# Reordering VectorE's work after the layer norm of the feed-forward part: receptance's mix ahead of level 0's scaling, first pair sums used ahead of level 1's scaling

### What is the reference?

```python
xa = _ln(x, ln1_w, ln1_b)
sx = concatenate([state[:, 1:2], xa[:, :-1]], axis=1) - xa
xxx = jnp.tanh((xa + sx * maa_x) @ maa_w1).reshape(b, l, 5, DM)
xxx = jnp.einsum('blfd,fde->blfe', xxx, maa_w2)
xk, xw, xv, xr, xg = ...                       # xa + sx * (maa_stack + xxx)
w = jnp.exp(-jnp.exp(time_decay + jnp.tanh(xw @ td_w1) @ td_w2))
r, k, v, g = xr @ Wr.T, xk @ Wk.T, xv @ Wv.T, silu(xg @ Wg.T)

def step(s, rkvw):                             # over all 512 positions
    r_t, k_t, v_t, w_t = rkvw
    a = k_t[..., :, None] * v_t[..., None, :]
    out = jnp.einsum('bhi,bhij->bhj', r_t, u * a + s)
    return (a + w_t[..., :, None] * s, out)
...
x1 = x + (groupnorm(out) * gn_w + gn_b) * g @ Wo.T
xc = _ln(x1, ln2_w, ln2_b)
sx2 = concatenate([state[:, 0:1], xc[:, :-1]], axis=1) - xc
xk2 = xc + sx2 * ffn_maa_k
xr2 = xc + sx2 * ffn_maa_r                     # receptance's mix
rr = jax.nn.sigmoid(xr2 @ Wfr.T)
kk = jnp.square(jax.nn.relu(xk2 @ Wfk.T))
return x1 + rr * (kk @ Wfv.T)
```

### Which lines change?

Behind the mix for Wfk (`toward` into MX[0]), VectorE's order was: scaling of level 0, scaling of level 1, use of pairs 0 and 1, receptance's mix (`toward` into MX[1]), use of pair 2. Now it is: receptance's mix, scaling of level 0, use of pair 0, scaling of level 1, use of pairs 1 and 2. From the scaling of level 2 on the order is as it was. No instruction is added or removed, and the other engines' programs are the same.

```diff
                 if nxt and ln != l:
                     start_history()
                 if nxt:
-                    scale_level(m, 0)
-                    scale_level(m, 1)
-                    first_pairs(m, ln, 0, 2)
                     dve.wait_ge(s["v_ready"], m + 1)
                 toward(XC, MX[1], l, V_FR, s["fr_in"])
                 if nxt:
-                    first_pairs(m, ln, 2, 3)
+                    scale_level(m, 0)
+                    first_pairs(m, ln, 0, 1)
+                    scale_level(m, 1)
+                    first_pairs(m, ln, 1, 3)
+                if nxt:
                     scale_level(m, 2)
                     first_pairs(m, ln, 3, 4)
                     scale_level(m, 3)
```

### What does the profiler show before the change?

How to read it: one execution, slowest core, us unless ns; L and a number is a source line. 1 busy time by engine, 2 the same in 40 slices (tenths; PEclk the granted TensorE clock), 3 DMA queues, 4 the chain that set the end, 5 groups by cost and what they waited for, 6 DMA issues and landing times.

```text
span 909.2 us, 15508 instructions
## 1 busy us (share of the span) xinstructions
PE 866.3 (95%) x6064; PEld 608.8 (67%) x6064; DVE 685.1 (75%) x1170; ACT 314.2 (35%) x507; POOL 297.0 (33%) x195
## 2 busy tenths in 40 slices
PE   5998999999999999999999999999999999989988
PEld 4674787648774687747876487746877478754754
DVE  4449967888679867798778886798677985788562
ACT  2153223532442314433235324423144423343132
POOL 0436022732236222541227312352225412273000
PEclk9699999999999999999999999999999999999999
DMA  9400000000000003300010300000000000000000
GB/s 336 187 1 0 3 1 1 1 1 0 0 0 0 1 1 96 136 1 2 1 46 31 110 3 1 1 1 23 0 0 0 0 25 2 1 0 24 3 0 24
DMA packets 5077, 24.15 MB, mean 27 GB/s; under 512 B 608, under 2 KB 1248, under 8 KB 2848
## 3 DMA queue, kind: packets, MB, share of 16 engines
q1 hardware_dynamic: 5024, 23.41, 7.2%
HBM read 21.31 MB, written 2.10 MB: 26 GB/s over the span
## 4 chain that ended last, share of the span: by engine, by line
PE 75%; DVE 7%; issue 4%; POOL 2%; ACT 2%; DVEq 0%; POOLq 0%; ACTq 0%
PE PT L566 13%; PE PO L575 7%; PE EX L711 6%; PE EX L699 6%; PE PO L584 5%; PE PM L566 5%; PE PO L726 5%; PE PT L676 4%; PE PM L575 4%; PE PO L566 2%; POOL PR L300 2%; PE PO L840 2%; PE EX L649 2%; PE PM L634 2%; PE PO L797 2%
## 5 line engine op out<-in xcount | busy, mean ns | idle before, releaser
L274 POOL TENSOR_TENSOR MX<-MX,XA 128x1024 f32<-128x1024 f32 x32 | 72.0, 2270 | 267.9 <-DVE MX L1049 267.9
L306 POOL TENSOR_TENSOR PR<-RB,KB 128x512 f32<-128x512 f32 x80 | 102.8, 1303 | 57.9 <-DVE KB L1057 41.1
L699 PE MATMUL EX<-PR,CONST 64*64 64x512 f32 (+1 forms) x352 | 57.4, 574 | 14.0 <-issue 7.1
L1086 DVE TENSOR_TENSOR RB<-RB,WT 128x512 f32<-128x512 f32 x56 | 45.5, 813 | 31.0 <-ACT KB L420 19.4
L300 POOL TENSOR_TENSOR PR<-RB,KB 128x512 f32<-128x512 f32 x16 | 27.0, 1708 | 106.7 <-ACT RB L395 106.7
L566 PE MATMUL PT<-MX,Wg 128*128 128x256 f32 x256 | 60.9, 386 | 0.1
L566 PE MATMUL PT<-MX,Wk 128*128 128x256 f32 x256 | 60.0, 393 | 0.0
L419 ACT ACTIVATE RB<-RB 128x512 f32<-128x512 f32 x56 | 36.3, 648 | 64.7 <-DVE KB L1057 59.2
L566 PE MATMUL PT<-XC,Wv 128*128 128x256 f32 x256 | 58.6, 381 | 0.0
L575 PE MATMUL PO<-Wo,XM 128*128 128x512 f32 x128 | 57.1, 599 | 0.0
L306 POOL TENSOR_TENSOR XM<-RB,KB 128x512 f32<-128x512 f32 x40 | 51.1, 1294 | 16.8 <-PE EX L699 16.8
(11 more groups left out here) (195 smaller groups left out, 1824.1 us busy)
## 6 DMA issues: line engine op xcount, KB each, us to landing
Wk<-squares SPq DMA_DIRECT2D x2, 1024.0 KB, 7.6
Wv<-squares SPq DMA_DIRECT2D x2, 1024.0 KB, 7.2
Wr<-squares SPq DMA_DIRECT2D x2, 1024.0 KB, 8.1
Wg<-squares SPq DMA_DIRECT2D x2, 1024.0 KB, 9.2
Wo<-squares SPq DMA_DIRECT2D x2, 1024.0 KB, 11.3
Wfk<-squares SPq DMA_DIRECT2D x2, 1024.0 KB, 12.3
Wfr<-squares SPq DMA_DIRECT2D x2, 1024.0 KB, 13.6
Wfv<-squares SPq DMA_DIRECT2D x2, 1024.0 KB, 14.7
```

The lines of the kernel that those rows point to most:

```text
L274: nc.gpsimd.tensor_tensor(mx[:, :, :, :], mx[:, :, :, :], XA[:, :, :, 1:T + 1], ALU.add).then_inc(s["mixed"], 1)
L306: nc.gpsimd.tensor_tensor(o[:, :].rearrange("p (k t s) -> p k t s", t=h, s=h), r.unsqueeze(3).broadcast_to(shape), k.unsqueeze(2).broadcas ...
L699: last = nc.tensor.matmul(EX[h][to:to + 64, j * BT:j * BT + wide], heads, PR[BUFFER[PAIRS[p][h]]][rows, lo_col:lo_col + wide], start=True, ...
L1086: last = nc.vector.tensor_tensor(halves(RB[(i + 1) % 4][:, :], h)[1], halves(RB[i % 4][:, :], h)[1], wl.unsqueeze(2).broadcast_to([P, nk, ...
```

### How fast was the old version?

| | before |
|---|---|
| median of 3 runs | 912.91 us (912.87 to 913.1) |
| the profiled execution's own time | 911.02 us |
| its span | 909.2 us |
| TensorE busy | 866.3 us (95%) |
| VectorE busy | 685.1 us (75%) |
| ScalarE busy | 314.2 us (35%) |
| GpSimd busy | 297.0 us (33%) |
| chain that ended last | TensorE 75%, VectorE 7%, issue 4%, GpSimd 2%, ScalarE 2% |

### Did it help?

The edit saved 0.81% of the run time.

| | before | after |
|---|---|---|
| median of 11 runs | 912.87 us | 904.92 us (903.25 to 910.53) |
| ratio | | 0.9919, 95% interval 0.9897 to 0.9942 |
| the profiled execution's span | 909.2 us | 901.7 us |
| TensorE busy | 866.3 us | 865.6 us |
| GpSimd busy | 297.0 us | 281.7 us |

The kernel became 0.8% faster. Eight of its eleven runs took 903.25 to 905.33 us at a mean granted clock of TensorE of 0.985 to 0.989, and three took 908.99 to 910.53 us at 0.979 to 0.981. TensorE does the same work in the same time; it waits less. GpSimd's busy time fell by 15.3 us although its program is the same, which is a sign that its products are in less contention.

The account below looks back on a forecast made before the run. TensorE was taken to bound the kernel, waiting only at a few gaps. Closed gaps give 8.8 us, slower first products and a new gap take back some 1.8: 912.9 - 8.8 + 1.8 = 905.9 us, range 902.5 to 911.

Parts of the forecast that it names:

- What bounds the kernel: Tile around 480 us: TensorE bounds, one product after the other; VectorE causes gaps of 0.92 and 0.34 us.
- The gaps that close: TensorE's gaps before pairs 3 and 5 both close: 1.26 us for each of seven tiles, 8.8 us in all.
- GpSimd's first products: First two products of a tile, 3.42 us on the chain, run beside VectorE without pauses, estimated at 0.1 us.
- The new gaps: Level 1's scaling makes pair 1's use about 0.7 us later; TensorE gets a new gap of 0.1 to 0.2 us.
- a cheap mix: Receptance's mix may be cheaper in its new place: four operations take 1258 ns at the median, 472 ns at best.
- the late use of pair 1: Slower case: level 1's scaling delays pair 1 and level 2 products over 1.5 us per tile; about 915 us.

### Why was the prediction right: the sum held, three of its terms did not?

The forecast was 905.9 us, and 904.92 us was measured, against 912.87 us before.

**What bounds the kernel: right.** The forecast said that TensorE bounds the kernel in this stretch and waits only at a few gaps, two of which belong to VectorE. TensorE sums a pair of GpSimd's products once VectorE has multiplied the sums of the pair before by v (has "used" it), because there is one set of banks for them. Receptance's mix stood between the arrival of pair 2's sums and their use, for 4.07 us. This is the main cause of the gain: moving the mix out of there closed the gaps of TensorE before pairs 3 and 5, 1.09 + 0.64 us in each of the four tiles that run inside the loops and 0.92 + 0.34 us in each of the three others, 10.7 us in all. The run that shows it is the kernel of before with only the mix moved, behind the use of pair 2: every gap but the one ahead of pair 0 went, and the kernel took 902.21 us against 911.97 us.

**The gaps that close: mechanism right, size too small.** The forecast took one tile, with 1.26 us, for all seven and came to 8.8 us. Tiles in the loop had 1.73 us; the sum is 10.7 us.

**GpSimd's first products: wrong in sign.** The forecast let them become 0.1 us slower beside a VectorE without pauses. They became faster, from 1.72 to 1.44 us each, because the mix hinders them less than the scalings of levels 0 and 1 did; with VectorE idle they take 1.27 us. That closed the gap of 0.43 to 0.54 us ahead of pair 0 in six tiles and shortened it from 1.40 to 0.79 us in the last, 3.4 us in all.

**The new gaps: seen, but sized at a sixth.** The forecast had pair 1 used 0.7 us later and gave the gap 0.1 to 0.2 us, 1.1 us in seven tiles. Measured are 0.23 us before pair 1 and 0.48 us before pair 2, in loop tiles 0.25 and 0.80 us, 6.3 us in all. The step that failed is the cost of VectorE's operations at the head of the stretch, where the mix and the scalings of levels 0 and 1 now run beside GpSimd's products. The forecast hoped for a cheap mix, since one or two of its operations come before GpSimd starts; it took 3.72 us for four (4.07 us in its old place). Then level 0's scaling, 0.69 us in its old place, took 1.99 us: it began at 477.47 us, while GpSimd's third product ran from 477.23 to 478.91 us, and ended 0.55 us after it. So pair 0's use started at 479.38 us, with the sums waiting since 478.6 us. Level 1's scaling took another 2.4 us between the two uses, and pair 1 was used 1.57 us after its sums came, against 0.24 us before: 1.3 us later, not 0.7.

The Trainium skill ("SBUF — State Buffer", "Who interferes with whom") says that a VectorE instruction with two inputs in SBUF contends with GpSimd instructions that read SBUF, that one with at most one such input, outside the 2-port performance modes, does not, and that ScalarE waits on nobody. The traces agree: the mix's operation goes from 0.48 to as much as 1.51 us, the uses of pairs with an input in PSUM keep their 0.68 us beside products, and ScalarE's copies take 0.69 and 0.67 us beside a product, against a median of 0.63 us, and leave it at 1.24 us. The Trainium skill ("SBUF — State Buffer", "SBUF: two separate sides") also says that whoever starts first keeps the shared pair of ports for the whole instruction and the other fully blocks. The scaling that ended 0.55 us after the product fits that. The kernel with only pair 0's use moved ahead fits it only in part: a product that started when a 0.69 us scaling had 0.59 us to go grew by 0.45 us, from 1.28 to 1.73 us.

**The terms together.** Forecast: -8.8 + 1.8 = -7.0 us, the 1.8 us being 0.7 for slower products and 1.1 for the new gaps. By the gaps: -10.7 - 3.4 + 6.3 = -7.8 us, and -7.95 us by the medians. The good total owes much to luck, as errors cancelled: 1.9 us and 4.1 us too little gain, 5.2 us too little loss.

**Could it have ended slower?** Yes, by one half of the change alone. With the mix moved to the head but level 1's scaling still ahead of pair 0's use, TensorE waits 2.62 to 2.77 us before pair 1, its granted clock falls for a few us behind that gap in three of the seven tiles, and the kernel took 922.0 us against 911.97 us. With only pair 0's use moved ahead of level 1's scaling, the gap before pair 3 grew from 0.92 to 1.62 us and the kernel took 918.36 us. The forecast counted the late use of pair 1 as a risk, and had no price for the two halves apart: each costs time alone, and of these two halves neither gains without the other. The added gaps are 4.9 of the 10.0 us that the first lost and 2.9 of the 6.4 us of the second. Most of the rest of the first is TensorE's clock: three falls behind the long gap, to 0.66 of full speed over 4 us in one of them, at some 1.5 us each. In the second there was one such fall, behind a gap of 1.78 us, at 1.7 us; 1.8 us of its loss stay open.

### What carries over to other kernels?

Where one engine's program serves a chain of another, put work that has no hurry right behind the step that the other engine waits for, and where the engine that shares its memory port is idle: the same four operations took 4.07, 3.72 and 1.67 us in three places. A pause in front of a wait is not free room if the work put into it runs slower there and delays what comes next. Read the gaps in each kind of tile (loop body and unrolled ends) before multiplying one tile's gap by the number of tiles, and price two halves of a reordering separately and together.

### What did the runs show of the hardware that was not expected?

GpSimd's product of 512 columns took 1.27 us alone, 1.44 us beside VectorE's `scalar_tensor_tensor` of 256 columns and 1.72 us beside its `tensor_tensor` of 512 columns, both with two inputs in SBUF. VectorE pays more: 0.69 us became 1.99 us. Gaps of TensorE of 2.76 to 2.77 us, in a program that otherwise keeps it busy, were followed by a fall of its granted clock in three of four tiles (in one of them 0.66 over 4 us), gaps of 2.62 to 2.63 us in none of three, and a gap of 1.78 us in one of four (0.63 over 4 us, where half of Wfk's product took 5.41 instead of 3.72 us).
